# Token-and-expert kernel: capacity search over expert tiles, with the found probabilities scattered per image and gathered once

### What does this kernel compute?

```python
capacity = int(1.25 * N / E)
probs = softmax(xf @ switch_w + switch_b)
prob_max, routes = max(probs), argmax(probs)
sort_idx = lexsort((-prob_max, routes))
rank = ...                      # place of the token among those of its expert
keep = rank < capacity
h = gelu(buf[:E] @ w1 + b1)     # 192 -> 768, per expert
o = h @ w2 + b2                 # 768 -> 192
y = where(keep, o[routes, dest_c], xf)
out = y * prob_max
result = h_before + out
```

### Which lines change?

- Each image's probability and token number are also stored, by three more indirect stores, into a small DRAM tensor `found` (`PXS`) at the same places as the rows. It is filled with zeros at the start.
- After the last store, one gather reads `found` as one partition of 128 tokens for each expert tile: 88 partitions. The search runs over these 128 elements per partition; the matrix that sums the counts of one expert's tiles is built on chip from the table of tiles.
- `PME` and its way through DRAM are gone, and so is the table of token numbers (`numbers` stays an argument).
- The loads of `w1` are issued once the last image's projections are done, those of `w2` once its output projection is; before, all waited for the last image's routing.
- In the weight split, GpSimd waits before the fourth expert's part of `w2` until the search's second key is there.

```diff
@@ -270,19 +270,21 @@
         ysb = batch("ysb", [128, 2, D])
         YT = batch("YT", [HC + 1, 2, T])
         ROW = batch("ROW", [128, 3, RW])
-        PME = batch("PME", [128, EXPERTS, TILES])
+        utrib = batch("utrib", [128, 128], BF16)
         batch_turn.close()
         load_turn = ExitStack()
         W2 = load_turn.enter_context(nc.sbuf_tensor("W2", [128, EXPERTS, FCH, 2, D], F32))
         load_turn.close()
         early("W2_W1H_place", [128, 2 * EXPERTS * FCH * D + 2 * EXPERTS * FF])
-        KEYS = max(TILES, NTP) * EXPERTS
-        arena = early("arena", [128, 4 * KEYS])
+        KEYS = NTP * EXPERTS
+        arena = early("arena", [128, 3072])
         WTM3 = arena[0:PIX, 0:PCH * D].rearrange("p (k d) -> p k d", k=PCH)
         QD = arena[0:HC, 0:4 * T].rearrange("p (s g t) -> p s g t", s=2, g=2)
-        GE, KEY, PX, TX = (arena[:, n * KEYS:n * KEYS + TILES * SPAN] for n in range(4))
+        GE, KEY, TS = (arena[0:NT, 2048 + n * 128:2048 + n * 128 + 128] for n in range(3))
+        PT = arena[0:NT, 2560:2816]
+        PX, TX = (PT.rearrange("p (n w) -> p n w", w=2)[:, :, w] for w in range(2))
         IN1 = arena[0:1, 0:NTP * EXPERTS].rearrange("p (n e) -> p n e", e=EXPERTS)
         IN2 = arena[0:1, KEYS:KEYS + NTP * EXPERTS].rearrange("p (n e) -> p n e", e=EXPERTS)
         ZR = early("ZR", [128, RW])
...
@@ -315,7 +317,7 @@
         TX2 = ctx.enter_context(nc.psum_tensor("TX2", [128, 3, 512], F32))
         YX = ctx.enter_context(nc.psum_tensor("YX", [128, 512], F32))
-        PD = nc.dram_tensor("probabilities", [EXPERTS, 128, TILES], F32, kind="Internal").ap()
+        PXS = nc.dram_tensor("found", [DUMMY + 128, 2], F32, kind="Internal").ap()
         XS = nc.dram_tensor("dispatched", [DUMMY + 128, RW], F32, kind="Internal").ap()
...
@@ -474,6 +480,11 @@
             sp.dma_start(B2[:, :, :], b2.partition_broadcast(128)).then_inc(s_set, 16)
             sp.wait_ge(d_set, 1)
+            flat = PXS.rearrange("(p n) w -> p (n w)", p=128)
+            words = (DUMMY + 128) // 64
+            for at in range(0, words, 3 * D):
+                n = min(3 * D, words - at)
+                sp.dma_start(flat[:, at:at + n], R[:, :, :].rearrange("p j d -> p (j d)")[:, 0:n]).then_inc(s_zero, 16)
             load_txt(0)
             def next_img(i):
                 sp.wait_ge(a_sq, i)
...
@@ -513,17 +524,13 @@
             body(NB - 1, False, False)
-            sp.wait_ge(d_row, NB)
-
-            sp.dma_start(PD.rearrange("e p g -> p e g"), PME[:, :, :]).then_inc(s_pd, 16)
-            sp.dma_start(TX, numbers).then_inc(s_px, 16)
-            sp.wait_ge(s_pd, 16)
-            sp.dma_start(PX, PD.rearrange("e (a b) g -> (e a) (b g)", b=SPAN)).then_inc(s_px, 16)
+            sp.wait_ge(p_qkv, 6 * NB)
             for e in range(0, EXPERTS, 4):
                 for c in range(2):
                     sp.dma_start(W1[0:HC, c, e:e + 4, :],
                                  w1[e:e + 4, c * HC:(c + 1) * HC, :].rearrange("e k f -> k e f")).then_inc(s_exp, 16)
             sp.dma_start(W1[HC:HC + 1, 1, :, :], b1.rearrange("(o e) f -> o e f", o=1)).then_inc(s_exp, 16)
+            sp.wait_ge(p_proj, 3 * NB)
             for e in range(EXPERTS):
                 sp.dma_start(W2[:, e, :, 1, :], w2[e].rearrange("(f p) d -> p f d", p=128)).then_inc(s_w2, 16)
...
@@ -535,7 +542,7 @@
             sp.dma_start(XS[DUMMY:DUMMY + 128, :], ZR[:, :]).then_inc(s_pad, 16)
             sp.wait_ge(s_pad, 16 * (EXPERTS + 1))
-            sp.wait_ge(s_scat, 48 * NB)
+            sp.wait_ge(s_scat, 96 * NB)
             def load_rows(k, u, free):
                 r = sp.value_load(TBI[0:1, 0, bass.ds(k, 1)], min_val=0, max_val=DUMMY)
...
@@ -607,6 +614,9 @@
                     gp.indirect_dma_start(XS[:, :], bass.IndirectOffsetOnAxis(ap=SLI[0:ROWS[j], j:j + 1], axis=0),
                                           ROW[0:ROWS[j], j, :], None, bounds_check=DUMMY - 1,
                                           oob_is_err=False).then_inc(s_scat, 16)
+                    gp.indirect_dma_start(PXS[:, :], bass.IndirectOffsetOnAxis(ap=SLI[0:ROWS[j], j:j + 1], axis=0),
+                                          ROW[0:ROWS[j], j, DX + 2:DX + 4], None, bounds_check=DUMMY - 1,
+                                          oob_is_err=False).then_inc(s_scat, 16)
             def image_low(i):
...
@@ -640,8 +650,18 @@
             body(NB + 1, False, True, False, False)
+            gp.wait_ge(d_idx, 1)
+            gp.wait_ge(s_scat, 96 * NB)
+            gp.wait_ge(g_r2, NB)
+            nc.gpsimd.tensor_tensor(ve2[:, :], epsc[:, :], epsc[:, :], ALU.add).then_inc(g_hold, 1)
+            gp.indirect_dma_start(PT, None, PXS.rearrange("(k n) w -> k (n w)", n=128),
+                                  bass.IndirectOffsetOnAxis(ap=SLI[0:NT, 0:1], axis=0),
+                                  bounds_check=DUMMY // 128, oob_is_err=False).then_inc(s_px, 16)
+
             for n, (high, low, weights) in enumerate(parts):
                 gp.wait_ge(a_split, n + 1)
+                if n == len(parts) - EXPERTS + 3:
+                    gp.wait_ge(d_key, 1)
                 nc.gpsimd.tensor_tensor(cut(low), weights, high, ALU.subtract).then_inc(g_split, 1)
...
@@ -668,8 +688,6 @@
             fetch(0, 0)
             fetch(1, 1)
             factors(0, 0)
-            gp.wait_ge(g_r2, NB)
-            nc.gpsimd.tensor_tensor(ve2[:, :], epsc[:, :], epsc[:, :], ALU.add).then_inc(g_hold, 1)
             with gp.Fori(0, NT // 4) as it:
                 for u in range(4):
                     k = it * 4 + u
...
@@ -819,6 +837,7 @@
             copy(cut(WEH[:, :, :]), WE[:, :, :]).then_inc(a_wh, 1)
             act.wait_ge(g_set, SETS)
             act.wait_ge(d_sw, 2)
+            act.wait_ge(s_zero, 16 * -(-((DUMMY + 128) // 64) // (3 * D)))
             square(0)
             image_high(1)
             body(0, True, False, False, True, True)
...
@@ -834,7 +853,7 @@
             act.wait_ge(s_exp, 16 * EXP_LOADS)
             act.wait_ge(s_set, 16 * SET_LOADS)
             act.wait_ge(d_row, NB)
-            act.wait_ge(s_scat, 48 * NB)
+            act.wait_ge(s_scat, 96 * NB)
             for n, (high, _, weights) in enumerate(parts):
                 if n == len(parts) - EXPERTS:
                     act.wait_ge(s_w2, 16 * EXPERTS)
...
@@ -1154,14 +1173,19 @@
             body(NB + 1, False, False, True, False)
+            pe.wait_ge(d_tab, 1)
+            for row in range(2):
+                mm(TX2[0:NT, 1, row:row + 1], TBF[0:1, row, 0:NT], ones[0:1, 0:1], start=True, stop=True)
+            mm(TX2[0:NT, 1, 128:128 + NT], ones[0:1, 0:NT], TBF[0:1, 1, 0:NT], start=True, stop=True)
+            mm(TX2[0:NT, 1, 8:8 + EXPERTS], ones[0:1, 0:NT], FE[:, :], start=True, stop=True).then_inc(p_col, 1)
             with pe.Fori(0, TAU_STEPS + IDX_STEPS) as n:
                 pe.wait_ge(d_cn, n + 1)
-                mm(TX2[:, 0, 0:1], blkh[:, :], CN[:, :], start=True, stop=True).then_inc(p_cnt, 1)
+                mm(TX2[0:NT, 0, 0:1], same[0:NT, 0:NT], CN[0:NT, :], start=True, stop=True).then_inc(p_cnt, 1)
             steps = TAU_STEPS + IDX_STEPS
             pe.wait_ge(d_cn, steps + 1)
             for n, found in enumerate((TAUL, IDXL)):
-                last = mm(TX2[:, 0, 8 * n:8 * n + 8], found[:, 0:1].broadcast_to([128, 128]), ident[:, 0:128:LANES],
+                last = mm(TX2[:, 0, 8 * n:8 * n + 8], found[0:NT, 0:1].broadcast_to([NT, 128]), first[0:NT, :],
                           start=True, stop=True)
             last.then_inc(p_cnt, 1)
...
@@ -1419,7 +1442,7 @@
                 if j == 0:
                     if not first:
-                        dve.wait_ge(s_scat, 48 * a)
+                        dve.wait_ge(s_scat, 96 * a)
                     dve.wait_ge(a_r, a + 1)
                     dve.wait_ge(d_rx, a + 1)
                 dve.wait_ge(p_proj, 3 * a + j + 1)
...
@@ -1483,8 +1506,6 @@
                 link(v.tensor_tensor(POS[:, :, :], POS[:, :, :], OH[:, :, :], ALU.mult))
                 link(v.tensor_reduce(SLF[:, :], POS[:, :, :], AX_X, ALU.add))
                 v.tensor_copy(SLI[:, :], SLF[:, :])
-                v.tensor_tensor(PME[:, :, bass.ds(3 * a, 3)].rearrange("p e j -> p j e"), OH[:, :, :],
-                                wide(ROW[:, :, DX + 2]), ALU.mult)
                 link(v.tensor_copy(ROW[:, :, DX + 3], TK[:, :]))
                 v.tensor_scalar(TK[:, :], TK[:, :], float(T), None, ALU.add).then_inc(d_row, 1)
                 dve.wait_ge(d_row, a + 1)
...
@@ -1581,6 +1602,13 @@
             dve.wait_ge(d_tab, 1)
+            dve.wait_ge(p_col, 1)
+            dve.wait_ge(s_scat, 96 * NB)
+            v.tensor_scalar(SLI[0:NT, 0:1], TX2[0:NT, 1, 0:1], 1.0 / 128, None, ALU.mult).then_inc(d_idx, 1)
+            link(v.tensor_copy(MX[0:NT, 0:1], TX2[0:NT, 1, 1:2]))
+            v.tensor_scalar(same[0:NT, 0:NT], TX2[0:NT, 1, 128:128 + NT], MX[0:NT, 0:1], None, ALU.is_equal)
```

(35 more changed lines are left out.)

### Where does the old version spend its time?

One profiled execution on the slowest core, in us unless ns is written; L12 is line 12 of the kernel. 1 busy time (PEld: TensorE's weight loads), 2 busy tenths in 40 slices (PEclk: granted clock), 3 DMA queues, 4 the chain that ended last, 5 costly groups with the idle time before them and its releaser, 6 DMA issues.

```text
span 1484.1 us, 48172 instructions
## 1 busy us (share of the span) xinstructions
PE 1306.2 (88%) x15571; PEld 1169.5 (79%) x15572; DVE 1105.3 (74%) x3729; ACT 706.4 (48%) x1306; POOL 618.9 (42%) x1101
## 2 busy tenths in 40 slices
PE   5799999999999999999999998000699999999996
PEld 4678888888888888888888886000699999999996
DVE  6467777777777777777777774788588888888885
ACT  0356566565665655656556553050244444444442
POOL 6223343343333433434333331284255555555554
PEclk9799999999999999999999996555699999999998
DMA  6122212222222122221222210660011111111110
GB/s 181 43 56 65 63 51 70 63 56 64 57 67 66 49 68 61 65 68 44 72 61 64 65 29 23 162 176 0 12 45 44 43 44 42 42 40 40 41 44 28
DMA packets 68639, 88.04 MB, mean 59 GB/s; under 512 B 13024, under 2 KB 58474, under 8 KB 68609
## 3 DMA queue, kind: packets, MB, share of 16 engines
q1 hardware_dynamic: 59778, 71.22, 18.3%
q0 software_dynamic: 8832, 16.45, 3.5%
HBM read 53.17 MB, written 18.44 MB: 48 GB/s over the span
## 4 chain that ended last, share of the span: by engine, by line
PE 68%; DVE 14%; issue 10%; ACT 4%; DVEq 1%; POOL 0%; DMA 0%; POOLq 0%; ACTq 0%
PE HX L1190 13%; PE G L900 10%; PE ST L999 6%; PE YX L1213 6%; PE ST L991 4%; PE TX L1201 4%; PE YX L1219 4%; PE Y L1013 3%; DVE MX L1396 3%; PE ST L958 3%; ACT PR L709 3%; PE G L885 2%; PE G L936 2%; PE G L886 2%; PE ST L966 2%
## 5 line engine op out<-in xcount | busy, mean ns | idle before, releaser
L1396 DVE TENSOR_REDUCE MX<-ST 108x4 f32<-108x468 f32 x288 | 167.2, 635 | 27.4 <-PE ST L966 27.4
L709 ACT ACTIVATE PR<-ST 117x1296 f32<-117x1296 f32 x96 | 120.2, 1252 | 111.4 <-PE ST L999 111.4
L866 ACT CAST HTH<-TX 128x384 fp32r<-128x384 f32 x176 | 75.7, 481 | 132.4 <-PE TX L1201 132.4
L900 PE MATMUL G<-WEH,imgH 121*108 121x194 f32 x512 | 137.6, 269 | 0.3 <-DVE WP L1331 0.3
L1013 PE MATMUL Y<-V,PR 117*54 117x17 f32 x4608 | 135.6, 205 | 0.3 <-DVE ysb L1414 0.3
L1013 PEld LDWEIGHTS Y<-V,PR 117*54 117x54 f32 x4608 | 126.1, 132 | 11.6 <-issue 1.0
L900 PE MATMUL G<-WEH,imgL 121*108 121x194 f32 x512 | 133.0, 260 | 0.0
L582 POOL TENSOR_TENSOR gpause<-neghalf 128x1 f32<-128x1 f32 x120 | 23.1, 193 | 263.3 <-DVE TK L1489 161.8
L900 PE MATMUL G<-WEL,imgH 121*108 121x194 f32 x512 | 132.9, 260 | 0.0
L854 ACT ACTIVATE HS<-HX 128x768 f32<-128x768 f32 x89 | 72.3, 812 | 113.7 <-PE HX L1190 113.7
L617 POOL TENSOR_TENSOR imgL<-img,imgH 121x1568 fp32r<-121x1568 f32 x32 | 113.4, 3543 | 29.7 <-DVE XN L1373 29.6
(11 more groups left out here) (265 smaller groups left out, 3793.9 us busy)
## 6 DMA issues: line engine op xcount, KB each, us to landing
img<-in_x SPq DMA_DIRECT2D x32, 741.1 KB
scratch<-dispatched SPq DMA_DIRECT2D x92, 102.0 KB, 1.9
V<-VT SPq DMA_DIRECT2D x32, 258.2 KB
W<-in_w SPq DMA_DIRECT2D x4, 1152.0 KB
W<-in_w SPq DMA_DIRECT2D x8, 576.0 KB, 9.8
V<-VT SPq DMA_DIRECT2D x32, 129.1 KB
WS<-in_wtok SPq DMA_DIRECT2D x5, 726.0 KB
V<-VT SPq DMA_DIRECT2D x32, 100.4 KB
```

Source lines behind the costliest of these rows:

```text
L709: nc.scalar.activation(PR[:, j % 2, :, :, :, :, :].rearrange("p m o g s q -> p m (o g s q)"), ST[0:KW, :, 0:8 * QB], ACT.Exp).then_inc(a_e ...
L866: copy(cut(HTH[:, 3 * b:3 * b + 3, :]), TX2[:, b, 0:384].rearrange("p (f n) -> p f n", f=3)).then_inc(a_ht, 1)
L900: mm(G[0:HT, 0, PLACE * j:PLACE * j + D + 2], cut(a[:, k, HT * j:HT * j + HT]), cut(w[:, k, :]), start=(k == 0 and a is imgH and w is WEH) ...
L1396: v.tensor_reduce(M[:, u, :, r, :], ST[0:2 * QB, r, 0:4 * KW].rearrange("p (t g k) -> p t g k", t=2, g=2), AX_X, ALU.max, negate=True).the ...
```

### How long did it take before?

| | before |
|---|---|
| median of 3 runs | 1490.15 us (1486.35 to 1493.76) |
| the profiled execution: time / span | 1485.88 us / 1484.1 us |
| TensorE busy | 1306.2 us (88%) |
| VectorE busy | 1105.3 us (74%) |
| ScalarE busy | 706.4 us (48%) |
| GpSimd busy | 618.9 us (42%) |
| 700 to 900 us (attention loop): TensorE busy | 193.27 of 200 us, clock 0.99 |
| 940 to 980 us: TensorE busy | 2.74 of 40 us, clock 0.50, DMA share 0.99 |
| 980 to 1040 us: TensorE busy | 4.12 of 60 us, clock 0.50, DMA share 0.10 |
| 1060 to 1460 us (expert loop): TensorE busy | 400.00 of 400 us, clock 1.00 |

### What was predicted before the run?

VectorE's capacity search was taken to set the end of the stretch between the loops, where TensorE has almost nothing to do. 1490 less 29 there plus 14 in the attention loop gave 1475, stated as 1474 us, range 1455 to 1494.

### Faster or slower?

New time over old: 1.061, so slower.

The changed kernel took 1580.49 us in the median of four runs (1573.01 to 1600.91), beside 1489.52 us for the kernel before (1486.35 to 1493.76). The ratio of the two is 1.061, with a 95% interval of 1.0553 to 1.0666: it is slower by 6%, some 91 us, where 15 us less were forecast. One of the four runs, 1600.91 us, lies over 1.5% above the fastest and counts as slow; without it the median is 1578.76 us and the ratio 1.060. In the profiled executions the span went from 1484.1 to 1571.2 us, and these 87.1 us can be laid out completely.

What follows compares the result with a forecast made beforehand.

Steps and rivals of the forecast that it cites:

- its later start: Search start, after the added stores land and one gather returns: put at 960 against 950.5 us, 9.5 us in the sum.
- the stretch between the loops: Between attention and expert loop, 950.5 to 1047.4 us, its end set by VectorE's capacity search: about 29 us earlier.
- the narrower steps: Capacity search: 128 elements a partition instead of 768, a step about 1.33 us; 41 steps save 27 to 28 us.
- the stall behind the weight split: Search operation that stood 12.66 us until GpSimd's split ended: goes, as the split pauses for the key; about 11 us.
- the doubled stores of the last images: Drain: the three further stores per image come twice in series, some 8 us of GpSimd.
- The path of the delay: Attention loop: rewrite slips about 1.5 us, mostly slack; residual copy, first exponential, then scores late: 0.5 us per image, 14 us.
- the strongest case against it: Attention loop: whole 1.5 us slip or slower 8-byte stores reach TensorE each iteration; 45 us lost, about 1506; slower: 0.13.
- The early loads of the weights: Earlier weight loads: gain nothing beyond letting the weight split start at about 956 us.

Runs made afterwards that it cites:

- the one with TensorE kept busy: The changed kernel with 14 matmuls of 112 columns per image, their result unread, added ahead of the waiting scores, all waits kept: 1540.11 us, ratio 1.0367.

### Why was the prediction wrong?

Forecast were 1474 us, with a range of 1455 to 1494; measured were 1580.49. The main cause, stated outright: the three added stores per image land after the point where the single row buffer must be rewritten. VectorE waits for them (68.9 us over 28 images, 2.46 us each), TensorE gets a gap in every image (1.46 us in the mean, where an image takes 27 us), and behind nine of these gaps, of 1.04 us and more, its clock fell from 2.4 to 1.2 GHz for 13.7 to 20.5 us at a time. Nine of 28 images were hit and took 36.2 us instead of 27.8. Of 106.6 us lost in the 28 images about 76 came with the fallen clock. With the small stores left out the kernel took 1451.21 us; with all six stores kept, but the rewrite waiting for three, 1473.51 us; with no added store, but 2.3 us of added vector work at that place of the old kernel, 1567.16 us (the old kernel itself beside these runs: 1484.08 and 1481.25 us).

- **The search was forecast rightly, its later start was not.** 29 us less were forecast for the stretch between the loops, from 27.5 for the narrower steps, 11 for the stall behind the weight split, and 9.5 against them because the search starts later; that term was to cover the doubled stores of the last images too. The search itself took 39.3 us less where 38.5 were forecast; a counting operation was put at 0.33 us and took 0.34. But its start moved by 18.5 us: 11.7 in the last three images before it and 6.8 behind the last one's stores. So the stretch gave 20.8 us, not 29. Against a miss of 106 us this is the small part.
- **The path of the delay was forecast rightly, its size too small.** The forecast let the last store land 1.5 us after the point of rewrite and gave most of that to slack, then the residual copy and the exponential, then TensorE: 0.5 us an image, 14 us in all. The common image showed just this chain with a wait of 1.96 us and a gap of 0.96, and took 27.5 us instead of 26.69. The inputs were short: the six stores ended 4.2 us later, not 3.9, and the landing was taken as 2.6 us each time, from one row of the drain, where it was 2.85 in a quiet image and often longer, with one wait of 5.9. A row that shows a landing once says nothing of its spread, and where landings had slack before, the old trace could not show the spread. The 19 images without a fallen clock cost 1.09 us each above the old ones; by that the whole loop would have lost 30 us.
- **The step that failed is that a gap was priced by its own length.** The sum read "about 0.5 us per image, 14 us in 29 images", and even the strongest case against it, 1.5 us in each of 30 images, ended at 1506 us. No term asked what the gap does to the granted clock. The clock's part is what the old kernel with a delay shows: a gap of 0.56 us cost 0.44 us an image (759.6 against 747.4 us in 28), one of 1.05 us cost 2.57, and one of 1.44 us cost 5.31. Twice the gap cost six times as much. The old trace had a warning: over the 28 images the clock was 1.00, and TensorE was busy 731.52 of 747.43 us; the only falls between 130 and 920 us came at 896 and 910 us, at the loop's end, in an image that had gaps of 2.1 and 1.1 us and took 31.65 us instead of 26.7. The Trainium skill, in "TensorE: Matmul & The Clock Gate", section "Part 1: The HAM clock gate", says that the gate goes by how busy the engine has been lately and has two levels. The trace agrees: the loop's falls stand behind gaps, and 0.76 us became 1.33 for the same three matmuls. What these runs add is the price: in the old kernel with 2.3 us of added vector work TensorE was busy 26.27 of 27.65 us in an image without a fall, and with one gap of 1.05 us in every image its clock fell in eight of 28.
- **The early loads of the weights were taken to gain nothing else; they probably cost something.** In the drain the 4.6 MB of `w2` were being issued from 1038.83 to 1052.30 us. The last store of the next-to-last image was issued at 1043.68, and the rewrite that waits for it began at 1052.72: 9.0 us, where 2.85 is usual. The last image's stores came 23.89 us behind those of the one before; it was 13.70 in the old kernel, 18.30 with the small stores left out, and 18.79 with all six kept but the rewrite waiting for three. So some 5 of the 10.2 us are there without the wait for the small stores, and without any small store the rewrite still began 7.3 us behind the last store's issue, with the loads of `w2` issued around it, where the old kernel, without them, has 2.65. That the loads cause this was read from the times and not tried by itself.

### What carries over to other kernels?

A DMA that reads a buffer holds it until it lands: before adding one, look for the next write to its source, and where the slack is short give the new reader a small source and a semaphore of its own. In a loop that keeps TensorE at its full clock, a new gap of half a microsecond per image cost no more than its length here, but gaps of 1.05 and 1.44 us cost 2.4 and 3.7 times theirs, because the clock fell with them; so price a new wait by a run with that delay alone, and not by its length. And take a landing time with its spread when it moves from slack onto the path.

### What did the runs show that had not been expected?

With 2.3 us of vector work added per image to the old kernel, TensorE had the same gap of 1.05 us in every image, and yet only every third or fourth image was hit, in a regular pattern (the images that began at 149.38, 265.81, 354.42, 470.66, 559.25 and 647.85 us, and two more, always three or four images apart), each at a cost of 5.66 us. In the changed kernel images with gaps of 1.49 and 2.11 us kept their clock while some with about 1.0 to 1.3 lost it. And early in the loop, ahead of the 28 images, all eight traces have the same gap of 0.92 or 0.93 us: the clock fell behind it in three of them (the changed kernel with a source of its own for the small stores, the one with TensorE kept busy, and the old kernel with 2.7 us of added vector work, none of it yet at that place), which cost some 11 us, and held in five. So the length of a gap alone does not decide whether the clock falls; what else does was not tried, and two executions that differ by such a fall differ by 11 us without any edit.

The wait behind the small stores ranged from 1.3 to 5.9 us in the same kernel, for the same number of words. Two things are in it. From the last store's issue to the rewrite it took 2.8 to 5.4 us. And in the image with the longest wait GpSimd itself began its stores 2.5 us later than usual, having waited for nothing that the profile shows:

```profile
649.80 1.35 POOL L614 DMA_INDIRECT dispatched<-ROW,SLI  x1 [3.15 <-issue]
```

That pause stands once, at the 18th image, in each of the three runs with six stores (also with TensorE kept busy and with a source of their own), and in none with three. Why is open for both; nothing here tells apart the scattered 8-byte writes, the row stores between them and other traffic.
